# Second PSUM bank for the up-projections of gated chunks 0 to 4, with a new instruction order on every engine

### What is the reference?

```python
x = layernorm(x + L0_attention(x))       # 16 heads of 8, full softmax over 256 keys
x = layernorm(x + L0_ffn(x))             # silu gate, two 512x512 gelu layers
x = layernorm(x + L1_attention(x))       # 16 heads of 8, biases, head mask
x = layernorm(x + L1_ffn(x))             # two layers of the following:
#   h = shift_token(x); q, k, v = split(h @ wqkv)      8 heads of 64
#   q, k normalised, scaled, rotated; attention in windows of 64 tokens
#   x = x + o @ wo
#   h = layernorm(shift_token(x)) * lg + lb
#   a, g = split(h @ w1 + b1)                          341 and 341 columns
#   x = x + (a * gelu(g)) @ w2 + b2
```

### Which lines change?

Gated chunks 0 to 4 had all seven places in bank 5. Now the second up-projection and the out-projection of these chunks lie in bank 7, as they already do for chunk 6. No instruction is added or removed. The step sequences of all five engines (tensor, vector, scalar, gpsimd, sync) are replaced by new ones; the pieces below show their style and where the gated steps stand near the end.

```diff
-GATED_BANKS = {0: (5, 5, 5, 5, 5, 5, 5),
-               1: (5, 5, 5, 5, 5, 5, 5),
-               2: (5, 5, 5, 5, 5, 5, 5),
-               3: (5, 5, 5, 5, 5, 5, 5),
-               4: (5, 5, 5, 5, 5, 5, 5),
+GATED_BANKS = {0: (5, 5, 5, 7, 5, 7, 5),
+               1: (5, 5, 5, 7, 5, 7, 5),
+               2: (5, 5, 5, 7, 5, 7, 5),
+               3: (5, 5, 5, 7, 5, 7, 5),
+               4: (5, 5, 5, 7, 5, 7, 5),
                5: (7, 7, 7, 6, 7, 6, 7),
                6: (5, 5, 5, 7, 5, 7, 5),
                7: (6, 6, 6, 0, 6, 0, 6)}
...
 ORDERS = {
     "tensor": one_by_one(
-        "project0 7, network 2, project0 1, network 1, turns0 1, network 5, project0 6, network 1, attention0 1, "
...
-        "gated5 2, weigh1 1, gated5 1, score1 1, weigh1 1, gated5 1, score1 1, weigh1 2, gated6 1, score1 1, gated6 1, "
-        "weigh1 4, gated5 1, weigh1 1, gated6 1, weigh1 1, gated5 1, weigh1 1, gated5 1, gated6 1, gated5 1, weigh1 1, "
-        "gated6 5, gated7 1, gated6 1, gated7 1, gated6 1, gated7 2, gated6 2, gated7 2, gated6 1, gated7 8, gated4 1"),
+        "network 4, project0 3, attention0 1, project0 10, loads 1, project0 3, prep1 1, gated4 1, project0 1, "
...
+        "gated5 1, weigh1 1, score1 1, weigh1 2, prep1 1, gated6 1, gated5 1, weigh1 1, gated6 1, weigh1 3, gated6 2, "
+        "weigh1 2, gated6 2, gated5 1, gated7 2, gated6 3, gated7 1, gated6 1, gated7 2, gated6 1, gated7 1, gated6 1, "
+        "gated7 4, gated6 1, gated7 3, gated4 1, gated5 1, gated7 1, gated6 1, gated4 1"),
```

### What did one profiled run look like?

How to read it: one execution, slowest core, us unless ns; L and a number is a source line. 1 busy time by engine, 2 the same in 40 slices (tenths; PEclk the granted TensorE clock), 3 DMA queues, 4 the chain that set the end, 5 groups by cost and what they waited for, 6 DMA issues and landing times. The chain is left out here.

```text
span 469.1 us, 10216 instructions; the slowest of 8 cores (465.4 to 469.8 us)
## 1 busy us (share of the span) xinstructions
PE 381.2 (81%) x3624; PEld 260.0 (55%) x3624; DVE 333.4 (71%) x750; ACT 295.7 (63%) x601; POOL 194.6 (41%) x291
## 2 busy tenths in 40 slices
PE   3587777899956997937799978888989999989663
PEld 2324333467834666413344556767767777768553
DVE  6388998763136444557897978989979898966554
ACT  1246566774225342736677778888988989988632
POOL 1877731110011022202267667682848395921120
PEclk9999999999979999768999999999999999999986
DMA  7823120000002002442001033100020101010000
GB/s 175 250 69 62 48 71 3 3 2 1 0 1 66 5 15 58 133 109 62 15 3 23 5 91 104 36 2 13 2 59 2 36 3 37 1 36 13 13 22 22
DMA packets 26707, 19.61 MB, mean 42 GB/s; under 512 B 4225, under 2 KB 23298, under 8 KB 26658
## 3 DMA queue, kind: packets, MB, share of 16 engines
q1 hardware_dynamic: 26658, 18.97, 16.2%
HBM read 8.54 MB, written 0.52 MB: 19 GB/s over the span
## 5 line engine op out<-in xcount | busy, mean ns | idle before, releaser
L588 DVE TENSOR_REDUCE attention_row_max<-psum 128x2 f32<-128x512 f32 x128 | 81.3, 683 | 27.7 <-PE psum L490 26.8
L619 ACT ACTIVATE attention_prob<-psum 128x512 f32<-128x512 f32 x128 | 69.9, 595 | 27.7 <-PE psum L495 27.0
L490 PE MATMUL psum<-attention_k_stack,attention_q_stack 64*128 64x256 bf16 x256 | 46.7, 298 | 23.2 <-DVE attention_row_max L588 12.7
L1416 POOL TENSOR_TENSOR local_qk<-local_terms 128x256 f32<-128x256 f32 x64 | 47.4, 761 | 20.9 <-DVE local_terms L1235 20.6
L1428 POOL TENSOR_TENSOR local_rlength<-local_length_held,base_minus_half 128x8 f32<-128x8 f32 x32 | 53.9, 1685 | 2.7
L1367 ACT ACTIVATE local_prob_q<-psum,local_bias,local_rlength 128x128 f32<-128x128 f32 x128 | 48.3, 463 | 5.9 <-DVE local_bias L1272 5.4
L85 PE MATMUL psum<-network_hid,network_h_parts 128*128 128x512 f32 x192 | 46.7, 397 | 0.0
L490 PEld LDWEIGHTS psum<-attention_k_stack,attention_q_stack 64*128 64x128 bf16 x256 | 15.8, 97 | 55.8 <-DVE attention_row_max L588 35.2
L85 PE MATMUL psum<-local_w_qkv_parts,local_shifted_parts 128*128 128x512 f32 x144 | 45.0, 424 | 1.4 <-DVE local_shifted_parts L90 0.9
L495 PE MATMUL psum<-attention_q_stack,attention_k_stack 64*128 64x256 bf16 x256 | 43.2, 283 | 0.8 <-ACT attention_prob L619 0.7
L1235 DVE TENSOR_TENSOR local_terms<-psum,local_rotary 128x512 f32<-128x512 f32 x64 | 40.9, 681 | 0.5 <-ACT local_squares L1322 0.5
(11 more groups left out here) (189 smaller groups left out, 935.4 us busy)
## 6 DMA issues: line engine op xcount, KB each, us to landing
attention_q_stack<-attention_qk_part SPq DMA_DIRECT2D x48, 64.0 KB, 2.1
attention_k_stack<-attention_qk_part SPq DMA_DIRECT2D x48, 64.0 KB, 2.1
local_v_middle<-local_v SPq DMA_DIRECT2D x12, 132.0 KB, 2.4
local_w_qkv<-in_local_w_qkv SPq DMA_DIRECT2D x2, 768.0 KB, 9.5
network_whole<-in_ffn_h SPq DMA_DIRECT2D x1, 1024.0 KB, 9.6
network_hid<-in_ffn_h SPq DMA_DIRECT2D x1, 1024.0 KB, 11.9
gated_w<-in_gated_w SPq DMA_DIRECT2D x2, 384.0 KB, 3.9
local_v_middle<-local_late_v SPq DMA_DIRECT2D x4, 132.0 KB, 2.3
```

The source lines that it names most:

```text
L490: return nc.tensor.matmul(self.scores_q[e][:, qt, :], q[first:first + GROUP_ROWS, u, P * qt:P * qt + P], k[first:first + GROUP_ROWS, u, :] ...
L588: nc.vector.tensor_reduce(self.row_max[(n + 1) % 2][:, :, 2 * u + e], self.scores_q[e], AX.X, ALU.max).then_inc(self.max_found, 1)
L619: nc.scalar.activation(self.prob[u % 4][:, e, :, :], self.scores_k[e], ACT.Exp, scale=float(HD) ** -0.5).then_inc(self.exp_done, 1)
L1416: nc.gpsimd.tensor_tensor(to[:, :, e, :], own[:, :, e, :], other[:, :, 1 - e, :], ALU.add).then_inc(self.added, 1)
```

### How fast was the old version?

| | before |
|---|---|
| median of 3 runs | 474.79 us |
| lowest, highest | 472.42, 484.42 us |
| profiled execution, own time | 471.71 us |
| span of the profiled core | 469.1 us (cores 465.4 to 469.8) |
| PE busy | 381.2 us (81%) |
| PE weight loads busy | 260.0 us (55%) |
| DVE busy | 333.4 us (71%) |
| ACT busy | 295.7 us (63%) |
| POOL busy | 194.6 us (41%) |

### What was predicted before the run?

In the local layers PE, DVE and ACT are all close to full, no one engine setting the pace; the end depends on how well the fixed orders dovetail. The undisturbed 472.4 us less about 2 us gave 470.5 us, between 462 and 480.

### Faster or slower?

Faster: a run takes 0.79% less time than it did.

| | before | after |
|---|---|---|
| median of the runs | 474.08 us (6 runs) | 469.10 us (6 runs) |
| lowest, highest | 472.42, 484.42 us | 467.91, 470.47 us |
| ratio to before, 95% interval | | 0.9921 [0.9899, 0.9944] |
| profiled execution, own time | 471.71 us | 470.47 us |
| span of the profiled core | 469.1 us | 468.4 us |

The kernel is 0.8% faster, about 3.7 us, and so within 2% of the time before. The ratio leaves out two slow executions of the kernel before (483.19 and 484.42 us), which the median of its six runs still contains. The two profiled executions understate the gain: the one of after was its slowest run (470.47 us), and the one of before (471.71 us) was faster than its timed runs.

What follows compares the result with a forecast made beforehand.

Steps and rivals of the forecast that it cites:

- The wait removed is worth 1 to 3 us: Local layers, chunks 0 to 4: up-projections no longer wait for DVE to read the one before from bank 5; 1 to 3 us won.
- A third of that goes back to waits on bank 7: Bank 7, shared with q/k projections held about 2.0 us: badly placed gated steps wait, costing a third of the win.
- way to a slower kernel: New orders open gaps in the first 270 us, or hit bank 7 twice per chunk: about 482 us; over 2% slower: 0.11.
- The tail is not made shorter by the banks: After 440 us, chunks 6 and 7 keep their old banks: no gain from banks; reordering effect about 1%, either sign.
- The stages before are reshuffled with either sign: Stages before local work: banks do not shorten them; new orders reshuffle them, an estimated effect of about 1%, either sign.

### Why the prediction held, and which steps of it missed

The forecast was 470.5 us from 462 to 480, and 469.1 us were measured, a ratio of 0.9921 [0.9899, 0.9944], about 3.7 us faster. The main cause has two parts. In the local layers the engines' order and the second bank work as a pair: PE's wait for the bank of the last up-projection fell from 2.3 to 0.4 us between 270 and 450 us, its wait for bank 7 stayed near nothing (0.3 us), and the stretch from attention 1 to the last local attention became 2.3 us shorter. Behind that the new order alone makes the last 20 us shorter by 1.8 us, over half of it in matmuls that run at a higher granted clock. Against this, the new kernel lost 3.0 us before the end of attention 1.

The closeness of the number is in part luck. The sum held about 2 us of gain by the banks and nothing for the tail and the stages before, which were given about 1% of either sign; in the profiles they came to -1.8 and +3.0 us (+2.1 in a second profile of the changed kernel) and largely cancel. The sum was also loose in itself: 1 to 3 us less a third is 0.7 to 2 us, and "about 2" is its upper end; and it started from the fastest run before, 472.4 us, and not from the median.

- **The wait removed is worth 1 to 3 us.** Right in size, as far as the runs show: PE's wait shrank by 1.9 us, and the stretch in which it lies by 2.3. That the wait costs time is shown by the new order with nearly all places back in bank 5: PE waited 9.1 us longer than in the changed kernel, and the stretch took 9.4 us more. It is not us for us, though: in a kernel that kept the old order until attention 1 and took the new order and banks from there the wait was as good as gone too (0.6 us), and the stretch only 0.7 us shorter than before.
- **A third of that goes back to waits on bank 7.** This missed in the changed kernel: PE waited 0.3 us there. The price of a badly placed step was right, though. The old order with the second bank in chunks 0 to 2 put PE 2.00 us behind a q/k projection and 2.16 us behind a v, where 2.0 us had been worked out from the square and the two products; its five such waits ran from 0.7 to 2.7 us. That kernel took 483.58 us, 2.35% more than before. The prediction's way to a slower kernel was real; the new order is what avoids it.
- **The tail is not made shorter by the banks.** True of the banks, yet the tail's own 1.8 us is missing from the sum, left in a general "either sign, about 1%". The row to read was there: PE's clock was 0.50 from 455 to 460 us, and the 18 up-projection matmuls of chunk 7 took 4.3 us on the path. With chunk 6's out-projection moved right ahead of them they take 2.9 us (1.95 + 0.97), or 1.0 us less on the path with the gap between them; another 0.6 us is won because VectorE no longer takes a step of chunk 6 ahead of chunk 7's statistics. Every kernel with the new order in its late part had a tail of 20.5 to 20.6 us, every one with the old 22.0 to 22.8, whatever the banks of chunks 0 to 4.
- **The stages before are reshuffled with either sign.** They came out about 2 to 3 us worse: kernels with the new order ended attention 1 at 262.7 to 263.9 us, those with the old order up to there at 260.9 to 261.8, as did one that took the new order only behind attention 0 (261.8). The clock alone does not explain it: the new order with nearly one bank spent 25.6 us at half clock before 260 us (median of the cores) against 23.9 in the kernel before, and still came 3.0 us later. What in the order costs the time stays open, and the cores of one execution lie 3 to 5 us apart at this mark. Whether it reaches the end is not settled either: with the old order kept until attention 0 was done the kernel measured 0.9896 [0.9866, 0.9926] beside 0.9942 [0.9911, 0.9972] for the changed one on the same chip, but with the old order kept until attention 1 it measured 0.9964 [0.9939, 0.9989], no gain over the changed kernel.

The gain can't be shared out between bank and order. With the new order and all but one of the ten moved places back in bank 5 the kernel took 480.07 us, 1.55% more than before, as PE then waited 9.5 us for VectorE to read the last up-projection out of bank 5 (gated_whole). In the old order the second bank in three chunks cost 2.35%. So each half nearly alone costs 1.5 to 2.4%, and together they gain 0.8%. The Trainium skill, "PSUM — Partial Sum Buffer", section "PSUM bank collisions raise a hardware error", has the rule that PSUM is guarded by bank and quadrant and not by address. All of these kernels guard by whole bank (a place in a bank waits for the bank's last user), and that is the wait seen in each of them: a step waits for whoever sat in the bank last, even a step of another stage.

### What carries over to other kernels?

A second buffer and a fixed instruction order are one change: judge neither with the other left as it was, since here the buffer alone cost 2.35% (in three of five chunks) and the order nearly alone 1.55%, while both together gained 0.8%. Before giving a stage a buffer that another stage uses, add up how long its present user holds it (here 0.61 + 2 x 0.68 us) and look for which steps of the fixed order would arrive in that time. In the last 20 us look at the granted clock and keep independent matmuls to put directly ahead of those on the path (here the up-projections then took 1.0 us less of it).

### What did the runs show of the hardware?

- The same matmuls on the path cost up to half as much again by what stood before them: the 18 up-projection matmuls of chunk 7 took 4.29 us at granted clock 0.50, and 2.92 us (1.95 + 0.97) where it was 0.80. There PE had worked without a gap from 454 to 457 us and the clock came back at 457; where it was busy 1.66 us of that stretch the clock stayed at half to 460.
- Busy time holds the clock. The 144 up-projection matmuls of the gated chunks were busy 24.6 us at a mean of 314 ns before, and 22.7 us at 297 ns after, though nothing in them changed. Up to 440 us the 108 of them that lie there took 17.4 and 17.1 us; nearly all of the difference is in the 36 behind that, where the granted clock falls.
- Waits and the clock come together. From 270 to 440 us the time at half clock was 0 us in the kernel before and 3.4 in the changed one, but 10.2 us where PE waited 9.5 us for bank 5 and 8.5 us where it waited 8.3 us for bank 7 (medians of the cores).
